# Peer-key expert layer: one-hot tables shared out anew between VectorE, ScalarE and GpSimd, row normalisation on ScalarE, index sums folded

### Which function is being tuned?

```python
hidden_states = _ln_t(t)                       # (t - mean) / sqrt(var + 1e-5)
q = (hidden_states @ Wq.T + bq).reshape(b, s, H, QD)
mu = jnp.mean(q, axis=-1, keepdims=True)
var = jnp.mean((q - mu) ** 2, axis=-1, keepdims=True)
q = (q - mu) / jnp.sqrt(var + 1e-05) * ln_g + ln_b
q0, q1 = (q[..., :HALF], q[..., HALF:])
s0 = jnp.einsum('bshq,eq->bshe', _l2norm(q0), _l2norm(keys0))
s1 = jnp.einsum('bshq,eq->bshe', _l2norm(q1), _l2norm(keys1))
sc0, ix0 = jax.lax.top_k(s0, K)
sc1, ix1 = jax.lax.top_k(s1, K)
cs = (sc0[..., :, None] + sc1[..., None, :]).reshape(b, s, H, K * K)
ci = (ix0[..., :, None] + ix1[..., None, :]).reshape(b, s, H, K * K)
fs, pos = jax.lax.top_k(cs, K)
fi = jnp.take_along_axis(ci, pos, axis=-1)     # expert numbers, 0 to 510
w = jax.nn.softmax(fs, axis=-1)
down = expert_down[fi]
up = expert_up[fi]
inner = jnp.einsum('bsd,bshkd->bshk', hidden_states, down)
act = jax.nn.gelu(inner, approximate=False)
out = jnp.einsum('bshk,bshko->bso', act * w, up)
```

### What was edited?

VectorE makes the one-hot tables of three groups instead of five. ScalarE finishes five: the first of them as before; for the other four GpSimd subtracts (iota minus pick, 2048 elements of each partition), and ScalarE takes the absolute value in one wide operation in place and then the same wide relu. GpSimd begins when VectorE has finished its three groups. ScalarE also normalises the rows of the next tile, as x * scale + shift, with the shift made once for all tiles. In `others` VectorE takes the statistics of the queries after the first sum instead of after the third. The products of which the picked expert numbers are the sums are folded in halves by additions (20 to 10; 54 to 28 to 14) before the reductions.

```diff
@@ -74,7 +74,7 @@
 FROWS = 3 * 3 * BKEYS
 XROWS = 3 * 3
 TG = 16
-DVE_GROUPS = 5
+DVE_GROUPS = 3
 ACT_GROUPS = P // TG - DVE_GROUPS
 SUM_BANKS = (4, 6, 7, 4)
 
...
@@ -687,6 +690,18 @@
             pool.wait_ge(s_xo_done, TILES + 1)
             nc.gpsimd.memset(BQ, 0.0).then_inc(s_bq_zero, 1)
             nc.gpsimd.memset(ONES, 1.0).then_inc(s_bq_zero, 1)
+
+            def differences(i):
+
+                pool.wait_ge(s_oh_done, i * DVE_GROUPS + DVE_GROUPS)
+                for g in range(1, ACT_GROUPS):
+                    wide = [P, TG, P]
+                    a = TG * (DVE_GROUPS + g)
+                    nc.gpsimd.tensor_tensor(OHA[g], IOTA2[:, :, 0].unsqueeze(1).broadcast_to(wide), EHI[:, a:a + TG].unsqueeze(2).broadcast_to(wide),
+                                            ALU.subtract).then_inc(s_apart_done, 1)
+
+            with pool.Fori(0, TILES) as i:
+                differences(i)
 
         @block.scalar
         def _(act):
...
@@ -919,6 +934,13 @@
                 act.wait_ge(s_ht_mm, t + 1)
                 nc.scalar.copy(HS.rearrange("p k t -> p (k t)"), ps[:, 4, :]).then_inc(s_hs_done, 1)
 
+            def normalise_row(t, first=False):
+
+                if not first:
+                    act.wait_ge(s_ht_mm, t)
+                nc.scalar.activation(HX, T[:, bass.ds(t, 1), :].rearrange("p a c -> p (a c)"), ACT.Identity,
+                                     scale=MVA[:, bass.ds(t, 1), 1], bias=SHIFT[:, bass.ds(t, 1)]).then_inc(s_hx_ready, 1)
+
             def normalise_queries(t, first=False):
                 act.wait_ge(s_qs_ready, t + 1)
                 if not first:
...
@@ -971,9 +993,13 @@
 
                 act.wait_ge(s_picka, i + 1)
                 for g in range(ACT_GROUPS):
-                    for t in range(TG):
-                        a = TG * (DVE_GROUPS + g) + t
-                        ins = nc.scalar.activation(OHA[g][:, t, :], IOTA, ACT.Abs, scale=-1.0, bias=PICKA[:, a:a + 1])
+                    if g == 0:
+                        for t in range(TG):
+                            a = TG * DVE_GROUPS + t
+                            ins = nc.scalar.activation(OHA[g][:, t, :], IOTA, ACT.Abs, scale=-1.0, bias=PICKA[:, a:a + 1])
+                    else:
+                        act.wait_ge(s_apart_done, i * (ACT_GROUPS - 1) + g)
+                        ins = nc.scalar.activation(OHA[g], OHA[g], ACT.Abs)
                     ins.then_inc(s_abs_done, 1)
                     act.wait_ge(s_abs_done, i * ACT_GROUPS + (g + 1))
                     nc.scalar.activation(OHA[g], OHA[g], ACT.Relu, scale=-1.0, bias=v("one")).then_inc(s_oha_done, 1)
...
@@ -986,6 +1012,8 @@
 
             def turn(i, first=False, last=False):
 
+                if not last:
+                    normalise_row(i + 1)
                 if not first:
                     stage_row(i - 1)
                 if not last:
...
@@ -1005,6 +1033,8 @@
                     scores(i + 1)
                 keep_numbers(i)
 
+            act.wait_ge(s_shift_done, 1)
+            normalise_row(0, first=True)
             hidden(0)
             act.wait_ge(s_kt_mm, 1)
             nc.scalar.copy(KT.rearrange("p a e -> p (a e)"), ps[:, 7, :]).then_inc(s_kt_out, 1)
...
@@ -1340,14 +1370,7 @@
             rsqrt(nc, step, sc[:, 32:48], MV4[:, :, 1], EPS, sc[:, 0:16], sc[:, 16:32])
             step(nc.vector.tensor_copy(MVA[:, :, 0], MV4[:, :, 0]))
             step(nc.vector.tensor_copy(MVA[:, :, 1], sc[:, 32:48]))
-            def token_rows(i):
-                return T[:, bass.ds(i, 1), :].rearrange("p a c -> p (a c)")
-
-            def normalise(t):
-                x = token_rows(t)
-                nc.vector.tensor_scalar(HX, x, MVA[:, bass.ds(t, 1), 0], MVA[:, bass.ds(t, 1), 1], ALU.subtract, ALU.mult).then_inc(s_hx_ready, 1)
-
-            normalise(0)
+            nc.vector.scalar_tensor_tensor(SHIFT, MVA[:, :, 0], -1.0, MVA[:, :, 1], ALU.mult, ALU.mult).then_inc(s_shift_done, 1)
 
             dve.wait_ge(s_d_in, 128)
             step(nc.vector.tensor_tensor(KSQ, KRAW, KRAW, ALU.mult))
...
@@ -1428,8 +1451,6 @@
 
             def turn(i, first=False, last=False):
 
-                if not last:
-                    normalise(i + 1)
                 if not first:
                     weights_and_one_hots(i - 1)
                 dve.wait_ge(s_sc_out, i * 2 + 2)
...
@@ -1437,12 +1458,12 @@
 
                 def others():
                     if not first:
-                        for d in range(3):
-                            sums(i - 1, d)
+                        sums(i - 1, 0)
                     if not last:
                         ins = query_stats(i + 1)
                     if not first:
-                        sums(i - 1, 3)
+                        for d in range(1, 4):
+                            sums(i - 1, d)
                         amounts(i - 1)
                     if last:
                         dve.wait_ge(s_len_out, i + 1)
...
@@ -1506,9 +1527,19 @@
                     eq = EQ[n].rearrange("p (h k) c -> p h k c", h=HEADS)
                     ins = nc.vector.tensor_tensor(eq, eq, CI16[n].unsqueeze(2).broadcast_to([P, HEADS, FIRST, cand]), ALU.mult)
                 step(ins)
+                folds = [[10], [28, 14]]
+                width = [CAND1, CAND]
+                for r in range(2):
+                    for n in range(2):
+                        if r < len(folds[n]):
+                            half, eq = folds[n][r], EQ[n]
+                            rest = width[n] - half
+                            ins = nc.vector.tensor_tensor(eq[:, :, 0:rest], eq[:, :, 0:rest], eq[:, :, half:half + rest], ALU.add)
+                            width[n] = half
+                    step(ins)
                 fif = FIF.rearrange("p (a n) -> p a n", a=2)
-                nc.vector.tensor_reduce(fif[:, 0], EQ[0], AX_X, ALU.add)
-                step(nc.vector.tensor_reduce(fif[:, 1], EQ[1], AX_X, ALU.add))
+                nc.vector.tensor_reduce(fif[:, 0], EQ[0][:, :, 0:width[0]], AX_X, ALU.add)
+                step(nc.vector.tensor_reduce(fif[:, 1], EQ[1][:, :, 0:width[1]], AX_X, ALU.add))
                 step(nc.vector.tensor_scalar(PICK[:, 1, :], FIF, 1.0 / EL, 0.5 / EL - 0.5, ALU.mult, ALU.add))
                 step(nc.vector.tensor_scalar(PICK[:, 1, :], PICK[:, 1, :], ROUND, -ROUND, ALU.add, ALU.add))
                 step(nc.vector.scalar_tensor_tensor(PICK[:, 2, :], PICK[:, 1, :], -float(EL), FIF, ALU.mult, ALU.add))
```

More of the change, by code:

```diff
@@ L336, in build @@
         FIF = at(7264, 128)
+        SHIFT = at(7168, TILES)
         ONES = at(7904, 128)
@@ L464, in build @@
         s_hx_ready = sem("hx_ready")
+        s_shift_done = sem("shift_done")
         s_ht_mm = sem("ht_mm")
@@ L491, in build @@
         s_oh_done = sem("oh_done")
+        s_apart_done = sem("apart_done")
         s_g_mm = sem("g_mm")
```

### Where does the old version spend its time?

One profiled execution on the slowest core, in us unless ns is written; L12 is line 12 of the kernel. 1 busy time (PEld: TensorE's weight loads), 2 busy tenths in 40 slices (PEclk: granted clock), 3 DMA queues, 4 the chain that ended last, 5 costly groups with the idle time before them and its releaser, 6 DMA issues.

```text
span 5043.7 us, 69926 instructions
## 1 busy us (share of the span) xinstructions
PE 4279.8 (85%) x22650; PEld 2596.1 (51%) x22656; DVE 3673.9 (73%) x7727; ACT 2654.4 (53%) x3976; POOL 563.1 (11%) x317
## 2 busy tenths in 40 slices
PE   3999999999999999999579967789856777777773
PEld 2555555555555555555248854445424555555553
DVE  7788888888888888888442240434376999999997
ACT  1677777777777777777211122233312544554453
POOL 1122222222222222221020000000010000000000
PEclk7999999999999999999789987889877787778786
DMA  1000000000000000000110000000100000000000
GB/s 42 2 3 2 3 2 3 3 2 3 2 3 3 2 3 2 3 3 2 51 58 1 1 9 0 24 13 13 53 14 6 5 2 4 4 2 4 4 4 5
DMA packets 39950, 45.63 MB, mean 9 GB/s; under 512 B 20152, under 2 KB 29371, under 8 KB 38591
## 3 DMA queue, kind: packets, MB, share of 16 engines
q1 hardware_dynamic: 39152, 43.90, 2.8%
q10 hardware_dynamic: 720, 0.68, 0.0%
HBM read 35.76 MB, written 8.80 MB: 9 GB/s over the span
## 4 chain that ended last, share of the span: by engine, by line
PE 74%; DVE 18%; ACT 3%; issue 3%; DMA 1%; DVEq 0%; SPq 0%; ACTq 0%; POOLq 0%; POOL 0%
PE psum L1613 12%; PE psum L1624 10%; PE psum L1615 9%; PE psum L1614 9%; PE psum L1894 4%; PE psum L1779 3%; PE psum L1599 3%; PE psum L1699 2%; PE psum L1700 2%; PE psum L1701 2%; DVE arena L1375 2%; DVE arena L1370 2%; PE psum L1812 2%; PE psum L1958 2%; PE psum L1939 2%
## 5 line engine op out<-in xcount | busy, mean ns | idle before, releaser
L1120 DVE SCALAR_TENSOR_TENSOR h_parts<-psum,h_parts 128x1024 fp32r<-128x1024 f32 x1024 | 1206.2, 1219 | 345.4 <-ACT h_parts L743 345.4
L743 ACT ACTIVATE h_parts<-psum 128x1024 fp32r<-128x1024 f32 x1024 | 994.9, 1024 | 556.5 <-PE psum L1599 556.5
L1613 PE MATMUL psum<-h_parts,w_parts 128*128 128x512 f32 x2044 | 900.2, 440 | 2.5 <-DVE h_parts L1120 2.5
L1615 PE MATMUL psum<-h_parts,w_parts 128*128 128x512 f32 x2044 | 808.5, 396 | 0.0
L1614 PE MATMUL psum<-h_parts,w_parts 128*128 128x512 f32 x2044 | 800.7, 392 | 0.0
L1127 DVE TENSOR_SCALAR arena<-psum,vec 128x512 f32<-128x512 f32 x1024 | 740.6, 751 | 2.7 <-PE psum L1615 1.2
L749 ACT ACTIVATE arena<-psum,vec 128x512 f32<-128x512 f32 x1024 | 698.9, 691 | 6.0 <-PE psum L1615 2.7
L1613 PEld LDWEIGHTS psum<-h_parts,w_parts 128*128 128x128 f32 x2044 | 382.1, 187 | 612.0 <-issue 450.7
L656 POOL TENSOR_TENSOR arena<-arena 128x1024 bf16<-128x1024 bf16 x256 | 487.8, 1906 | 1873.3 <-PE psum L1599 1207.0
L1624 PE MATMUL psum<-arena 128*32 128x512 f32 x4096 | 545.5, 605 | 0.9 <-ACT arena L749 0.9
L1615 PEld LDWEIGHTS psum<-h_parts,w_parts 128*128 128x128 f32 x2044 | 383.7, 188 | 90.1
(11 more groups left out here) (289 smaller groups left out, 5408.8 us busy)
## 6 DMA issues: line engine op xcount, KB each, us to landing
arena<-feature_parts SPq DMA_DIRECT2D x512, 2.2 KB
arena<-in_mlp_w SPq DMA_DIRECT2D x2, 4096.0 KB, 15.2
arena<-in_qkv_a SPq DMA_DIRECT2D x8, 768.0 KB, 4.3
arena<-in_x SPq DMA_DIRECT2D x4, 1024.0 KB, 9.9
position_bias<-arena SPq DMA_DIRECT2D x256, 16.0 KB
arena<-position_bias SPq DMA_DIRECT2D x8, 512.0 KB, 3.5
arena<-in_f_q_w SPq DMA_DIRECT2D x1, 4096.0 KB
out_x<-arena SPq DMA_DIRECT2D x16, 256.0 KB, 2.3
```

Of the source, the lines that this page charges most:

```text
L743: nc.scalar.activation(h1[:, g % 2, 0, two, :], ps[:, two, :], ACT.Relu).then_inc(s_hi_done, 1)
L1120: nc.vector.scalar_tensor_tensor(h1[:, g % 2, 1, two, :], ps[:, two, :], 0.0, h1[:, g % 2, 0, two, :].bitcast(F32), ALU.max, ALU.subtract) ...
L1613: mm(z, w1p[:, 0, :], hi, start=True, stop=False)
L1615: mm(z, w1p[:, 1, :], hi, start=False, stop=True).then_inc(s_z2_done, 1)
```

### What were the times without the change?

| | before |
|---|---|
| time, median of three runs | 5046.3 us |
| the profiled execution, its time | 5045.76 us |
| its span | 5043.7 us |
| granted PE clock, mean | 0.897 |
| busy in the stretch 4200 to 4400 us: PE, DVE, ACT, POOL | 154.77, 189.00, 107.17, 0.00 us |
| PE clock in that stretch | 0.79 |
| inner products (L1958) of two successive middle turns begin at | 4422.09 and 4495.31 us |
| one normalisation of a tile on DVE (L1348), mean | 546 ns |
| the two reductions of expert numbers: 1280 and 3456 elements (L1510, L1511), mean | 1486 and 3742 ns |
| share of the chain that ended last: PE, DVE, ACT (whole kernel) | 74%, 18%, 3% |

### What happened to the run time?

New time over old: 0.9875, so faster.

The changed kernel takes 4983.99 us (median of four, 4977.72 to 4987.11) against 5046.43 us before: a ratio of 0.9875, 95% interval 0.9858 to 0.9892, or 62.4 us less. Timed a second time, on the chip of the last experiments, it ran in 0.9894 of the time before (0.9877 to 0.9910): 4987.51 against 5042.36 us.

The account below looks back on a forecast made before the run. It took the expert stage's turns as bound by a chain of waits, PE then VectorE: 3.6 us in 14 turns is 50, plus 4 in first and last turns, less 6 in the tail, about 48 off 5046: 5000 us, range 4986 to 5028.

Parts of the forecast that it names:

- the main mechanism: Early in an expert-stage turn: statistics follow the first sum, not the third, so the amounts come 2.7 us earlier.
- one price for PE's products: PE's expert products in each turn: 0.8 us for every group of tables, from 4445.3 on.
- An ordinary turn gains 3.6 us (2.5 early, 1.1 late): Expert stage, 14 turns: 2.5 us with statistics after the first sum, 1.1 us from folded reductions; 50 us in all.
- VectorE waits 0.87 us for the third sum: Early in the turn: VectorE already waited 0.87 us for the experts, so work taken off it there is mostly hidden.
- The normalisation comes off VectorE's list: Expert-stage turn: 0.55 us of normalisation leaves VectorE, beside two one-hot groups of 2.3 us and part of two reductions.
- The tables keep up if GpSimd needs under 4.9 us: Early in the turn: GpSimd's four subtractions take about 3.8 us each, ahead of ScalarE; up to 4.9 each costs nothing.
- First and last turns 4 us: First and last turns of the expert stage: some 4 us gained, beside 50 us in the 14 others.
- The tail loses 6 us: End of the kernel: 6 us lost, as the last tables wait for VectorE, GpSimd and five ScalarE groups.
- The forecast's 23.7 us for ScalarE's five groups: ScalarE's chain in a turn: one group of 4.8 + 2.0 and four of 2.0 + 2.0, with gaps from 20.2 to 23.7 us.

Follow-up runs that it names:

- the last experiments: Kernel before with PE reading one-hot tables in whole rows, 0.9952 of the time before; and the changed kernel timed again without edit, 0.9894.

### Why was the prediction wrong?

The prediction was 5000 us, in a range from 4986 to 5028; measured were 4984, two below its lower end. The direction was right, and so was the main mechanism. Of the terms of the sum, the one that failed most is the gain in the first and the last turn, put at 4 us and measured as 8.8, of which 3.9 are not shown to come of the change; the ordinary turns gave 3.7 us more and the tail 1.7 us more than forecast. Three steps of the reasoning were wrong as well: the size of VectorE's wait, what taking the normalisation off VectorE pays, and one price for PE's products whichever engine had written the tables.

Some words first. A turn runs from one copy of the picks by ScalarE, when PE has transposed them, to the next. Its early half ends where VectorE multiplies the summed weights with the activations, its late half is the rest, and the tail is what follows the last copy. All sums of waits are over the 14 turns between the first copy and the fifteenth.

**What made the kernel faster.** Mostly that VectorE no longer waits for the third sum before it takes the statistics of the queries. With that order as the only change the kernel ran in 0.9950 of its time, 24.5 us less, and its expert stage was 32.9 us shorter, 29.1 of them in the 14 turns, where the full change gives 58.2 and 53.7; VectorE's wait for PE's expert products fell from 26.8 us in 14 turns to 0.3. Part of this gain can be had otherwise: with the moved comparisons and the moved normalisation alone, in the old order, the kernel took 17.4 us less, and the new order on top of them shortened the stage by 17.5 us more. The folded reductions are the second part: without them the late half of every turn is 1.3 us longer, some 20 us in 16 turns. The part that gives the change its name, comparisons handed from VectorE to ScalarE and GpSimd, is worth only some 3 to 5 us once the order is changed: with the tables shared out as before and all else changed, the kernel took 0.9899 of the time before, where the full change took 0.9875 and 0.9894 in two timings, with overlapping intervals; its stage, counted from the first copy of the picks, was 3.3 us longer than in one profile of the full change and 5.3 longer than in the other.

**An ordinary turn gains 3.6 us (2.5 early, 1.1 late).** Measured 3.83: 2.53 early and 1.30 late. Right in size, with the late half 0.2 us short: the reductions and additions came to 4.0 us instead of 5.2, which is 1.2, and the last 0.1 is not found in single rows. Over 14 turns this made 53.7 us instead of 50.

**VectorE waits 0.87 us for the third sum.** This step failed. It was read from one turn of the timeline, 73.2 us long, the shortest of the fourteen; their mean is 74.14 us. VectorE's waits for the expert products were 1.9 us a turn. The turns differ with the granted clock at which PE's inner products at their start run. The windows of two of them in the kernel before, each after some 5 us in which PE had stood idle; the clock is the column ahead of the last two:

```profile
4347.40:4353.60 6.20, 6.16 (x32) 5.99 (x32) 0.60 0.00 0
4422.09:4426.80 4.71, 4.71 (x32) 4.57 (x32) 0.79 0.00 0
```

6.2 us at 0.60 against 4.7 at 0.79; the early halves of these two turns are 35.2 and 33.8 us, so what PE lost there came out at the third sum. The early gain was still right in size, as the turn after the change was drawn as 69.6 us, where it is 70.3: both ends were too short by about as much. With the new order alone the early half stood at 32.66 us in nearly every turn, the clock no longer seen in it. In the full change it is seen again: VectorE reaches the first sum sooner and waits 2.0 us a turn there for PE, and the early halves run from 31.4 to 32.9 us. By the Trainium skill (TensorE: Matmul & The Clock Gate, Part 1) PE's default is the throttled state, which activity releases. The rows agree in part: 0.60 and 0.79 in stretches that begin behind idle time, 1.00 in the first expert products of the full change, behind 17 us of queries. But within the same products the clock then fell to 0.52, with PE busy throughout, and the two stretches at 0.60 and 0.79 had nearly the same idle time ahead of them (5.18 and 4.96 us). What sets the clock of a given turn stays open.

**The normalisation comes off VectorE's list.** It did, and paid nothing; this step failed. It had stood in the time in which VectorE waits for PE to transpose the picks. 7.6 us of work in 14 turns became 8.0 us of wait, and with the new order and VectorE comparing five groups the early half was 32.69 us with the normalisation on VectorE and 32.67 without.

**The tables keep up if GpSimd needs under 4.9 us.** Right: they took 3.60 us each where 3.8 was forecast, and ScalarE's last table comes when PE wants it. But one price for PE's work was wrong. PE was faster than thought, 5.32 us for the expert products instead of 6.45, because only three groups instead of five are read with their elements 32 bytes apart (61 to 64 ns a product against 26 to 28). The prediction had 0.8 us for each group, whichever engine had made it. When PE read all tables as neighbouring elements, with nothing else changed in the kernel before (and so multiplied the wrong elements), its first 96 products took 28 ns each and the kernel 26.2 us less. That shorter stretch on PE is most of why the moved work gave 17.4 us in the old order, and not nothing: the early half fell by 1.3 us, PE's products by 1.1.

**First and last turns 4 us.** This is the term that failed most: measured were 8.8. The last turn gave 3.6, and this was the change: it has no queries, so PE is early, and there the two comparisons less count in full, 2.3 us, beside 1.3 from the folds. The start of the stage gave 5.2, and of this only the 1.3 of the folds is shown to be the change. The rest was luck as far as the runs show: to the first copy of the picks the kernel before took 122.6 us, the changed kernel 117.4 in one profile and 119.9 in the other, and the kernel with its order alone changed, which does the same work there as the kernel before, 120.1, with PE busy for 76.3 us instead of 81.4 at a granted clock of 0.80 instead of 0.78.

**The tail loses 6 us.** Measured 4.3. Its last rows in the changed kernel:

```profile
4943.77 14.29 POOL L700 TENSOR_TENSOR late<-arena 128x2048 bf16<-128x2048 bf16 x4 [50.86 <-DVE late L1436]
...
4960.86 2.00 ACT L1005 ACTIVATE late<-late,vec 128x2048 bf16<-128x2048 bf16 x1
...
4962.91 0.60 PE L1970 MATMUL psum<-arena,late 128*128 128x12 bf16 x16 [3.23 <-ACT late L1005]
4963.55 0.56 DVE L1443 TENSOR_REDUCE arena<-psum 128x128 f32<-128x384 f32 x1 [7.12 <-PE psum L1970]
```

The last table of the kernel before, whose last picks were copied at 5009.35:

```profile
5028.28 2.00 ACT L979 ACTIVATE late<-late,vec 128x2048 bf16<-128x2048 bf16 x1
```

GpSimd begins 6.5 us after the copy of the last picks (4937.29), ScalarE then needs 3.8 us for each of four groups, and PE, VectorE and the output follow. The last table is there 25.6 us after the copy, where it was 20.9 before. The chain is as forecast. The forecast's 23.7 us for ScalarE's five groups leaves 4.2 for each of the four with wide operations, gaps included; they overlap to 3.8, which would make 1.4 of the 1.7 us.

Together the stage gave 58.2 us for a forecast of 48: 8.8 for 4 in the first and last turns, 53.7 for 50 in the ordinary turns, and a loss of 4.3 for 6 in the tail. The other 4 of the 62.4 us between the medians lie ahead of the stage or in the spread of the runs. So of the 14 us between forecast and result about 6 are the change (3.7 in the ordinary turns, 1.7 in the tail, 0.9 in the first and last), and the other 8 are not shown to be: 3.9 at the start of the stage and 4.2 outside it. The second timing gave 55 us less; by its ratio, 0.9894, the kernel would have come to 4993, inside the range. The lower end of the range was 14 us under its middle, too near for four terms that each could miss by 2 to 5 us and a difference between chips and runs of some 5 us.

### What carries over to other kernels?

Where two engines meet inside a turn, ask which operation behind the meeting point doesn't need what is waited for, and put it first: the change of order alone gave 24.5 us here, the moved work alone 17.4, and after the order the 32 us of comparisons taken off VectorE were worth 3 to 5 us, since most of them were traded for wait. Take a turn's length and its waits as means over all turns, not from one, above all where an engine's clock changes between them. And look at the layout in which a small matmul's weights lie: written for the convenience of the engine that makes them, they can cost PE more than twice the time.

### What did the runs show of the hardware?

- Expert products with 128 x 128 bf16 weights and 12 columns take 26 to 28 ns each with the weights' elements side by side and 61 to 64 ns with them 32 bytes apart, the short ones at a granted clock of 0.52 and of 1.00 alike, the long ones at 0.82 and 1.00.
- GpSimd subtracts 2048 bf16 elements with broadcast inputs in 3596 to 3608 ns, 64 times, beside a VectorE that searches for maxima; the searches took 411 ns instead of 409.
- PE's granted clock differed from turn to turn of one loop: the same 32 inner products took 6.2 us at 0.60 and 4.7 us at 0.79, each behind some 5 us of idle time; and it fell from 1.00 to 0.52 within one run of expert products, with PE busy throughout.
- ScalarE's absolute value on 2048 bf16 elements in place takes 1.9 us, 16 narrow ones for the same table 4.78.
